# Splitting the x table's products by columns, K's diagonals ahead of the first statistics, and transform tables loaded behind the last gather, in a one-layer vision tower

## The chip, the cores and the metric

One core of one Trainium2 chip runs the whole kernel. The metric is the device time of one launch in microseconds, and lower is better. Times come from repeated launches; the profile is of one further execution of the same program.

## The reference

The kernel computes three levels of patch tokens of eight 64 x 64 images, fused to 256 tokens of width 192, adds a class token, then a long-convolution layer and a mixture-of-experts layer, each on a layer norm and with a residual. Cut to what matters here:

```
# tokens: pixels (or 2x2, 4x4 patches) gathered along a Hilbert curve, 16 to a token
outs = [gather(x, idx_p).reshape(B, n, 16*p*p*3) @ W_p.T + b_p for p in (1, 2, 4)]
h = concat([outs[0], interp(outs[1]), interp(outs[2])]) @ Wf.T + bf      # 8 x 256 x 192
h = concat([cls_tok, h])                                                # 8 x 257 x 192

# long convolution with a kernel K made of 64 complex exponentials per channel
delta = softplus(log_delta);  dA = delta[:, None] * (A_real + 1j * A_imag)
CB = C_mat * (exp(dA) - 1) / A * B_mat
K[d, l] = real(sum_n CB[d, n] * exp(dA[d, n] * l))
h = h + irfft(rfft(layernorm(h), 2L) * rfft(K, 2L))[:L]

# experts: top 2 of 8, each 192 -> 768 -> 192 with gelu
h = h + moe(layernorm(h), w_fc, w_proj, w_gate)
```

## The kernel before

**The tables for K.** The step l of K is written as 8a + b, with a from 0 to 31 and b from 0 to 7. A y table (`ytab`, 192 channels x 8 values of b) and an x table (`xtab`, 32 values of a x 192 channels) hold the exponentials, with the 64 states as real and imaginary parts on the 128 partitions. Each entry is an envelope times a sine. ScalarE writes the envelopes and sines, and VectorE multiplies them together. The x table is made in four parts `k` of 8 values of a (`XP`); `part_done(k)` (lines 973 to 977) waits for the envelope and the sine of its part and multiplies 8 x 192 = 1536 columns in place. K itself is 48 products (`NG`), one for each group of 4 channels (`CG`), over all 32 values of a, with the 32 rows of a group's output in one of four strips of PSUM (lines 1447 to 1455); the profile counts two matmuls for each. A product of the group's 4 channels with each other gives more than is wanted, so VectorE picks out the diagonals (`kd`, lines 1042 to 1049, four instructions with the constant `cmask`), TensorE regroups them (L1464), ScalarE copies the result (L743), and TensorE transforms it (L1473) to `khat`.

**The tokens.** POOL gathers pixels with indirect DMAs: 8 for level 1, and 16 for each half of level 0 (`raw0`, line 598, semaphore `raw0_in[half]`). ScalarE's `by_image(half)` (L723) waits for all 16 of a half and sorts them by image, TensorE's `turn_level0(half)` (L1410) turns them, ScalarE's `turned` copies them back (L730), and `fused(half)` (L1424) makes the tokens of 128 positions for all eight images, in pairs of images, which ScalarE copies to `h` (L756).

**The first norm.** VectorE makes the statistics of the first half's 8 rows (`bn_stats` L1036, `bn_aggr` L1039), adds epsilon (`root("half")`, L1016), and POOL raises to the power -1/2 (L605). The second half follows in pairs of images (`first_stats(c)`, L1055 and on); `first_norm(0)` (L1008) normalises the first pair on VectorE into `u`. POOL takes the roots in order: the half's, then the pairs'.

**The transforms.** `transform(c)` on TensorE (L1487) takes a pair of `u` with the table `fwd`; VectorE multiplies by `khat` (L1135 and on) and `inverse(c)` (L1533) takes the table `inv`. The first transform waits for `four_in`, which counts four loads: `fwd` and `inv` (512 KB each) and the two gate weights `wga`, `wgb`.

**Weight bounds.** In between, TensorE takes 18 pieces of 512 KB of the expert weights (`bounds(n)`, L1377, 8 matmuls each), loaded into four rooms by SP (L520); the load of piece n waits until TensorE has taken piece n - 4.

**Order.** Each engine runs one list written out by hand; nothing is planned at run time. The lists around the change are: for SP, all 18 bound pieces, then fwd, inv, then the gate weights, then (much later) the expert weights; for POOL, the gathers one after another, then the roots; for VectorE, the y table, `z_shared`, the sum into `zt` (L1026, which waits for ScalarE), the four x products, the first half's statistics and root, K's diagonals, then the second half; for TensorE, `fused(0)`, bound pieces 14 and 15, K, `turn_level0(1)`, bound pieces 16 and 17, the regrouping, `fused(1)`, K's transform, `transform(0)`. The experts' 40 blocks follow from about 160 us to the end.

## Time and profile before

| | |
|---|---|
| median of 3 runs | 335.48 us |
| lowest, highest | 333.14, 336.66 us |
| the profiled execution, its own time | 335.33 us |
| its span in the trace | 333.5 us |
| TensorE, VectorE, ScalarE, POOL busy | 85%, 68%, 53%, 52% of the span |

The span runs from the first to the last instruction of the trace; 1.83 us of the profiled execution's own time lie around it. All positions are microseconds from the start of the span. PE is TensorE, PEld its weight loads, DVE is VectorE, ACT ScalarE, POOL GpSimd, and SP the engine that issues most DMAs; SPq marks an issue. The granted clock is TensorE's, as a share of its full speed.

### The profile page before, as it was taken

To read this page: it belongs to the slowest core of one execution; us is meant where nothing else is said; L and a number is where in the kernel's file an instruction comes from. 1 tells how busy PE (TensorE), PEld (TensorE's weight loads), DVE (VectorE), ACT (ScalarE), POOL (GpSimd) and SP (SyncE) were. 2 spreads that over 40 slices of the span, in tenths; PEclk is the share of its full clock that TensorE was granted. 3 is DMA by queue.
4 is the path that set the end of the run, shared out by engine and by line. 5 is a ranking of instruction groups with operands and counts; after the bars stand their busy time and mean duration, and the time that the engine had idled before them with its cause. 6 is when DMAs were issued, how large, how long until landed. Compare 5 with 4: busy or idle time off the path is not lost.

```text
span 333.5 us, 7370 instructions
## 1 busy us (share of the span) xinstructions
PE 282.4 (85%) x2480; PEld 219.0 (66%) x2480; DVE 227.0 (68%) x518; ACT 176.5 (53%) x271; POOL 173.6 (52%) x149
## 2 busy tenths in 40 slices
PE   0295999799999998148798999999999999999950
PEld 0295858695555655147576788888878888877840
DVE  3899998759979956999898944444455544544430
ACT  5899975245243477920688744444444444444420
POOL 4777777202020336205377666666666667666431
PEclk9996569799999999757999999999999999999995
DMA  6878276600055503663995223232332323322200
GB/s 187 278 159 326 70 256 222 242 2 0 3 169 162 143 24 104 183 198 87 326 343 112 31 41 52 42 51 44 52 50 36 43 43 46 53 42 26 23 0 0
DMA packets 22960, 35.59 MB, mean 107 GB/s; under 512 B 5206, under 2 KB 16332, under 8 KB 22926
## 3 DMA queue, kind: packets, MB, share of 16 engines
q1 hardware_dynamic: 13262, 26.77, 25.1%
q0 software_dynamic: 8960, 7.25, 14.1%
q10 hardware_dynamic: 704, 1.10, 1.0%
q8 instruction: 23, 0.38, 0.5%
q14 instruction: 11, 0.09, 0.1%
HBM read 29.52 MB, written 7.16 MB: 110 GB/s over the span
## 4 chain that ended last, share of the span: by engine, by line
PE 72%; ACT 9%; DMA 7%; DVE 6%; issue 3%; SPq 1%; POOL 1%; POOLq 0%; DVEq 0%
PE ps L1620 19%; PE ps L1635 11%; PE ps L1643 7%; PE ps L1533 6%; PE ps L1487 6%; PE ps L1630 6%; ACT wroom L678 2%; ACT wroom L689 2%; PE ps L1612 2%; DMA sroom<-x_rows,idx 2%; DMA sroom<-a_imag 2%; DMA out<-sroom,idx 2%; PE ps L1377 2%; DMA uroom<-w_proj 1%; PE ps L1452 1%
## 5 line engine op out<-in xcount | busy, mean ns | idle before, releaser
L638 POOL DMA_INDIRECT out<-sroom,idx x40 | 64.3, 1607 | 50.9 <-DVE sroom L1319 29.7
L1620 PE MATMUL ps<-wroom,sroom 128*128 x400 | 71.6, 326 | 3.6 <-issue 2.7
L1326 DVE SCALAR_TENSOR_TENSOR sroom<-ps,wsc,sroom 128x768 f16<-128x768 f32 x40 | 40.7, 1016 | 37.5 <-ACT sroom L890 37.5
L890 ACT ACTIVATE sroom<-ps,wsc 128x768 f16<-128x768 f32 x40 | 36.0, 901 | 50.3 <-PE ps L1643 50.3
L629 POOL DMA_INDIRECT sroom<-x_rows,idx x40 | 46.4, 1161 | 29.8 <-DVE idx L1294 17.9
L886 ACT ACTIVATE sroom<-ps,wsc 128x768 f32<-128x768 f32 x40 | 36.1, 902 | 42.4 <-PE ps L1620 42.4
L1620 PEld LDWEIGHTS ps<-wroom,sroom 128*128 128x128 f16 x400 | 38.3, 98 | 26.5 <-issue 5.4
L1635 PE MATMUL ps<-wroom,sroom 128*128 x480 | 46.5, 247 | 0.2 <-DVE sroom L1326 0.2
L605 POOL TENSOR_TENSOR rstd<-veps,mhalf 128x2 f32<-128x2 f32 (+3 forms) x11 | 10.4, 944 | 56.5 <-DVE veps L1016 56.5
L598 POOL DMA_INDIRECT sroom<-px,id_sb x32 | 34.6, 1081 | 9.8 <-issue 9.8
L1635 PEld LDWEIGHTS ps<-wroom,sroom 128*128 128x128 f16 x480 | 37.3, 97 | 3.4 <-issue 0.5
L1319 DVE TENSOR_SCALAR sroom<-ps,gate 128x192 f32<-128x192 f32 x40 | 16.7, 418 | 31.1 <-PE ps L1635 28.2
L1643 PE MATMUL ps<-cst,sroom 128*128 128x128 f32 x240 | 32.7, 273 | 0.0
L1630 PE MATMUL ps<-wroom,sroom 128*128 x240 | 26.6, 246 | 1.1 <-ACT sroom L890 1.1
L1643 PEld LDWEIGHTS ps<-cst,sroom 128*128 128x128 f32 x240 | 26.4, 141 | 0.0
L1533 PE MATMUL ps<-sroom,inv_sb 128*128 128x384 f32 x64 | 21.6, 489 | 0.0
L1487 PE MATMUL ps<-uroom,fwd_sb 128*128 128x384 f32 x64 | 21.4, 488 | 0.0
L1366 PE MATMUL ps<-wroom,sroom 128*48 128x128 f32 x64 | 8.9, 306 | 14.5 <-DVE wroom L951 14.5
L1630 PEld LDWEIGHTS ps<-wroom,sroom 128*128 128x128 f16 x240 | 19.5, 98 | 1.6 <-issue 1.3
L1366 PEld LDWEIGHTS ps<-wroom,sroom 128*48 128x48 f32 x64 | 8.4, 139 | 14.7 <-issue 14.4
L1487 PEld LDWEIGHTS ps<-uroom,fwd_sb 128*128 128x128 f32 x64 | 12.0, 190 | 8.3 <-issue 0.3
L1533 PEld LDWEIGHTS ps<-sroom,inv_sb 128*128 128x128 f32 x64 | 11.8, 190 | 8.1 <-issue 0.7
(275 smaller groups left out, 480.1 us busy)
## 6 DMA issues: line engine op xcount, KB each, us to landing
stage<-w_fc SPq DMA_DIRECT2D x5, 512.0 KB, 4.4
stage<-w_proj SPq DMA_DIRECT2D x5, 512.0 KB, 5.4
stage<-w_proj SPq DMA_DIRECT2D x4, 576.0 KB, 5.4
uroom<-w_fc SPq DMA_DIRECT2D x4, 512.0 KB, 5.9
uroom<-w_proj SPq DMA_DIRECT2D x4, 512.0 KB, 4.9
x_rows<-sroom SPq DMA_DIRECT2D x2, 800.0 KB
sroom<-w_fc SPq DMA_DIRECT2D x4, 384.0 KB, 4.6
sroom<-w_fc SPq DMA_DIRECT2D x8, 192.0 KB, 4.7
```

What stands on the lines that cost most here:

```text
L598: nc.gpsimd.indirect_dma_start(raw0[:, half, g * B * 3:(g + 1) * B * 3], None, t["px0"], bass.IndirectOffsetOnAxis(ap=id0[:, half * GP + g ...
L629: nc.gpsimd.indirect_dma_start(xs[:, r, :], None, x_rows, bass.IndirectOffsetOnAxis(ap=idx[:, i:i + 1].bitcast(U32), axis=0), bounds_check ...
L638: nc.gpsimd.indirect_dma_start(out_rows, bass.IndirectOffsetOnAxis(ap=idx[:, i:i + 1].bitcast(U32), axis=0), o_sb[:, i % O_RING, :], None, ...
L886: nc.scalar.activation(hs[:, par].rearrange("p (k n) -> p k n", k=2), ps[:, 0:2, 0:H // 2], ACT.Gelu_apprx_tanh, scale=fc_back).then_inc(h ...
L890: nc.scalar.activation(hh[:, par].rearrange("p (k n) -> p k n", k=2), ps[:, 2:4, 0:H // 2], ACT.Copy, scale=h_scale).then_inc(hh_ready, 1)
L1326: v.scalar_tensor_tensor(out=hl[:, par].rearrange("p (k n) -> p k n", k=2), in0=ps[:, 2:4, 0:H // 2], scalar=h_scale, in1=hh[:, par].rearr ...
L1487: ins = mm(ps[:, 2 * f + k, 0:2 * D], lhsT=fwd[:, m, kt * P:(kt + 1) * P], rhs=u[:, m, 2 * c:2 * c + 2, :], start=m == 0, stop=m == 1)
L1533: ins = mm(ps[:, y_bank(c) + lt, 0:2 * D], lhsT=inv[:, kt, lt * P:(lt + 1) * P], rhs=yhat[:, kt, 2 * c:2 * c + 2, :], start=kt == 0, stop= ...
L1620: ins = mm(ps[:, half, 0:H // 2], lhsT=x3[:, par, x * P:(x + 1) * P], rhs=fc16[:, bass.ds(e * H + (w * N_FC + half * (H // 2)), H // 2)], ...
L1630: mm(ps[:, 5 + par, 0:D], lhsT=hh[:, par, k * P:(k + 1) * P], rhs=pj16[:, bass.ds(e * HT * D + (N_PJ + k * D), D)], start=k == 0, stop=False)
L1635: ins = mm(ps[:, 5 + par, 0:D], lhsT=hidden[:, par, k * P:(k + 1) * P], rhs=pj16[:, bass.ds(e * HT * D + k * D, D)], start=False, stop=k = ...
L1643: ins = nc.tensor.transpose(ps[:, 2 + k // 3, (k % 3) * P:(k % 3 + 1) * P], hs[:, par, k * P:(k + 1) * P], ident)
```

## The change

The x table's products are split by columns: the first 36 groups (144 channels, `first_cols`) and the last 12 (48 channels, `last_cols`). VectorE makes the last columns of parts 0 and 1 ahead of the sum into `zt`, then after it the first columns of all four parts, then the last columns of parts 2 and 3: eight instructions for four. TensorE starts K when six of the eight are counted and waits for eight before group 36. By VectorE's order the six are the two small ones of parts 0 and 1 and the four large ones. VectorE's work on K's diagonals stands ahead of the first half's statistics. SP waits for all 16 gathers of level 0's second half before it issues `fwd`, `inv` and the gate weights.

```
--- before.py
+++ after.py
@@ -68,6 +68,7 @@
 UNITS = 3 * NE
 UNIT_ROOM = [0, 0, 1, 0, 2, 1, 0, 2]
 READY_UNITS = 11
+FIRST_GROUPS = 36
 
 
 def units_beside(i):
@@ -530,6 +531,7 @@
             sp.dma_start(fwd_k[:, :, :], t["fwd_k"]).then_inc(fk_in, 16)
             for n in range(8, 2 * BOUND_PIECES):
                 bound_load(n)
+            sp.wait_ge(raw0_in[1], 16 * GP)
             sp.dma_start(fwd[:, :, :], t["fwd"]).then_inc(four_in, 16)
             sp.dma_start(inv[:, :, :], t["inv"]).then_inc(four_in, 16)
             sp.wait_ge(gate_zero, 2)
@@ -970,11 +972,13 @@
                     dve.wait_ge(t2_sb, 1)
                 fraction(xe[k], whole_turns(4 if k < 2 else 0, XP, D), xfrac_ready, k + 1)
 
-            def part_done(k):
+            def part_done(k, cols):
                 dve.wait_ge(xenv_ready, k + 1)
                 dve.wait_ge(xsin_ready, k + 1)
-                v.tensor_tensor(xtab[:, k * XP:(k + 1) * XP], xtab[:, k * XP:(k + 1) * XP], xe[k],
-                                ALU.mult).then_inc(xtab_ready, 1)
+                part = xtab[:, k * XP:(k + 1) * XP, cols]
+                v.tensor_tensor(part, part, xe[k][:, :, cols], ALU.mult).then_inc(xtab_ready, 1)
+
+            first_cols, last_cols = slice(0, CG * FIRST_GROUPS), slice(CG * FIRST_GROUPS, D)
 
             for k in range(TA // XP):
                 part(k)
@@ -1020,17 +1024,27 @@
 
             dve.wait_ge(zs_ps, 1)
             v.tensor_copy(z_shared[ROW0:P, :], ps[ROW0:P, 6, 0:D]).then_inc(zs_sb, 1)
+            part_done(0, last_cols)
+            part_done(1, last_cols)
             dve.wait_ge(zs_sb, 1)
             dve.wait_ge(z_ps, 1)
             dve.wait_ge(z_sb, 1)
             v.tensor_tensor(zt[ROW0:P].rearrange("p (g b) d -> p g b d", b=2),
                             ps[ROW0:P, 0:4, 0:2 * D].rearrange("p g (b d) -> p g b d", b=2),
                             bc(bc(z_shared[ROW0:P, :], 1, 2), 1, 4), ALU.add).then_inc(z_sb, 1)
-            part_done(0)
-            part_done(1)
-            part_done(2)
-            part_done(3)
-
+            for k in range(4):
+                part_done(k, first_cols)
+            part_done(2, last_cols)
+            part_done(3, last_cols)
+
+            dve.wait_ge(kps_ready, 1)
+            k_all = pf[:, 2048:2048 + D * TB].rearrange("p (g a c) -> p g a c", c=CG, a=TA)
+            own.link(v.tensor_scalar(kd, k_all[:, :, :, 0], C["cmask"][:, 0:1], None, ALU.mult))
+            for c in range(1, CG - 1):
+                own.link(v.scalar_tensor_tensor(out=kd, in0=k_all[:, :, :, c], scalar=C["cmask"][:, c:c + 1], in1=kd,
+                                                op0=ALU.mult, op1=ALU.add))
+            v.scalar_tensor_tensor(out=kd, in0=k_all[:, :, :, CG - 1], scalar=C["cmask"][:, CG - 1:CG], in1=kd,
+                                   op0=ALU.mult, op1=ALU.add).then_inc(ksb_ready, 1)
             for b in range(B):
                 dve.wait_ge(h_sb, b // 2 + 1)
                 own.inc(v.bn_stats(stats[:, b], h[:, 0, b]))
@@ -1039,14 +1053,6 @@
                 own.inc(v.bn_aggr(mv[:, b], stats[:, b]))
             own.sync()
             half_root = root("half")
-            dve.wait_ge(kps_ready, 1)
-            k_all = pf[:, 2048:2048 + D * TB].rearrange("p (g a c) -> p g a c", c=CG, a=TA)
-            own.link(v.tensor_scalar(kd, k_all[:, :, :, 0], C["cmask"][:, 0:1], None, ALU.mult))
-            for c in range(1, CG - 1):
-                own.link(v.scalar_tensor_tensor(out=kd, in0=k_all[:, :, :, c], scalar=C["cmask"][:, c:c + 1], in1=kd,
-                                                op0=ALU.mult, op1=ALU.add))
-            v.scalar_tensor_tensor(out=kd, in0=k_all[:, :, :, CG - 1], scalar=C["cmask"][:, CG - 1:CG], in1=kd,
-                                   op0=ALU.mult, op1=ALU.add).then_inc(ksb_ready, 1)
 
             def first_stats(c):
 
@@ -1445,9 +1451,11 @@
             for n in range(14, 16):
                 bounds(n)
             pe.wait_ge(ytab_ready, 1)
-            pe.wait_ge(xtab_ready, 4)
+            pe.wait_ge(xtab_ready, 6)
             pe.wait_ge(zs_sb, 1)
             for g in range(NG):
+                if g == FIRST_GROUPS:
+                    pe.wait_ge(xtab_ready, 8)
                 rows, at = TA * (g % 4), 2048 + (g // 4) * P
                 ins = mm(pf[rows:rows + TA, at:at + P],
                          lhsT=ytab[:, 0, CG * g:CG * g + CG, :].rearrange("p c b -> p (c b)"),
```

## Rows read from the trace of the kernel before

**Rows 1.** The chain of waits, 53 to 83 us: start us, us, what.
```profile
59.64 1.85 issue
61.48 4.49 PE ps L1452 x96
65.98 1.88 PE ps L1410 x16
67.86 1.02 PE ps L1377 x16
68.88 0.96 PE ps L1464 x93
69.84 2.80 PE ps L1424 x16
72.64 2.60 PE ps L1473 x16
75.24 5.16 PE ps L1487 x16
```

**Rows 2.** Timeline of TensorE: start, us, instruction, idle before it.
```profile
59.00 0.63 PE L1377 MATMUL ps<-uroom 128*128 128x128 bf16 x8 [0.71 <-DMA uroom<-w_proj]
```

**Rows 3.** Timeline of VectorE, 52 to 78 us.
```profile
52.83 1.76 DVE L1026 TENSOR_TENSOR sroom<-ps,sroom 64x1536 f32<-64x1536 f32 x1 [1.04 <-ACT sroom L717]
54.62 6.76 DVE L976 TENSOR_TENSOR wroom<-wroom 128x1536 f32<-128x1536 f32 x4
61.30 2.17 DVE L1036 BATCH_NORM_STATS2 stats<-hroom 128x6 f32<-128x192 f32 x8
...
64.18 0.17 DVE L1016 TENSOR_SCALAR veps<-mv 128x8 f32<-128x8 f32 x1
66.04 0.62 DVE L1044 TENSOR_SCALAR wroom<-ps,cst 128x384 f32<-128x384 f32 x1 [1.68 <-PE ps L1452]
...
68.00 0.62 DVE L1048 SCALAR_TENSOR_TENSOR wroom<-ps,cst,wroom 128x384 f32<-128x384 f32 x1
71.25 0.62 DVE L1055 BATCH_NORM_STATS2 stats<-hroom 128x6 f32<-128x192 f32 x2 [2.64 <-ACT hroom L756]
...
73.17 1.25 DVE L1008 TENSOR_SCALAR uroom<-hroom,mv,rstd 128x192 f32<-128x192 f32 x4 [0.82 <-POOL rstd L605]
...
77.93 0.56 DVE L1135 TENSOR_TENSOR sroom<-ps,khat 128x384 f32<-128x384 f32 x1 [0.21 <-PE ps L1487]
```

**Rows 4.** Busy us (instructions) in stretches, granted clock, DMA share, GB/s.
```profile
61.00:62.00 1.00, 0.52 (x20) 0.55 (x24) 1.00 (x4) 0.00 (x0) 0.00 (x0) 0.97 1.05 413
62.00:63.00 1.00, 1.00 (x28) 1.00 (x21) 1.00 (x5) 0.00 (x0) 0.00 (x0) 0.50 1.03 393
65.00:66.00 1.00, 1.00 (x29) 0.80 (x22) 0.00 (x0) 0.00 (x0) 1.00 (x1) 0.83 0.02 8
```

**Rows 5.** Timeline of ScalarE, 63 to 65 us.
```profile
63.59 0.60 ACT L723 ACTIVATE hroom<-sroom 128x384 f32<-128x384 f32 x1 [3.81 <-DMA sroom<-px,id_sb]
```

**Rows 6.** Timeline of POOL, 57 to 73 us.
```profile
57.50 1.37 POOL L598 DMA_INDIRECT sroom<-px,id_sb  x1 [0.30 <-issue]
64.51 1.68 POOL L605 TENSOR_TENSOR rstd<-veps,mhalf 128x8 f32<-128x8 f32 x1 [5.65 <-DVE veps L1016]
72.44 0.70 POOL L605 TENSOR_TENSOR rstd<-veps,mhalf 128x2 f32<-128x2 f32 x1 [6.25 <-DVE veps L1016]
```

**Rows 7.** DMA queues, 62 to 63 us: packets, MB, share of 16 engines.
```profile
q0 software_dynamic: 31, 0.01, 4.5%
```

**Rows 8.** The expert loop's gathers (line 629).
```profile
DMA to landing us min/median/max: 2.2/2.7/7.4
```

**Rows 9.** SP's issue of fwd; then the last gate weight, KB, us to landing.
```profile
55.47 0.77 SPq L533 DMA_DIRECT2D fwd_sb<-fwd  x1
...
wgb<-w_gate SPq DMA_DIRECT2D x1, 2.0 KB, 7.8
```

**Rows 10.** VectorE's waits, whole span: us in total, times, longest us.
```profile
DVE hroom L1149 <- PE ps L1533: 3.3, 3, 1.6
```

More of the change, by code:

```diff
@@ L70 @@
 READY_UNITS = 11
+FIRST_GROUPS = 36
 def units_beside(i):
@@ L532, in _ @@
                 bound_load(n)
+            sp.wait_ge(raw0_in[1], 16 * GP)
             sp.dma_start(fwd[:, :, :], t["fwd"]).then_inc(four_in, 16)
@@ L971, in part, with part_done @@
                 fraction(xe[k], whole_turns(4 if k < 2 else 0, XP, D), xfrac_ready, k + 1)
-            def part_done(k):
+            def part_done(k, cols):
                 dve.wait_ge(xenv_ready, k + 1)
                 dve.wait_ge(xsin_ready, k + 1)
-                v.tensor_tensor(xtab[:, k * XP:(k + 1) * XP], xtab[:, k * XP:(k + 1) * XP], xe[k],
-                                ALU.mult).then_inc(xtab_ready, 1)
+                part = xtab[:, k * XP:(k + 1) * XP, cols]
+                v.tensor_tensor(part, part, xe[k][:, :, cols], ALU.mult).then_inc(xtab_ready, 1)
+            first_cols, last_cols = slice(0, CG * FIRST_GROUPS), slice(CG * FIRST_GROUPS, D)
             for k in range(TA // XP):
@@ L1022, in _ @@
             v.tensor_copy(z_shared[ROW0:P, :], ps[ROW0:P, 6, 0:D]).then_inc(zs_sb, 1)
+            part_done(0, last_cols)
+            part_done(1, last_cols)
             dve.wait_ge(zs_sb, 1)
@@ L1028, in _ @@
                             bc(bc(z_shared[ROW0:P, :], 1, 2), 1, 4), ALU.add).then_inc(z_sb, 1)
-            part_done(0)
-            part_done(1)
-            part_done(2)
-            part_done(3)
+            for k in range(4):
+                part_done(k, first_cols)
+            part_done(2, last_cols)
+            part_done(3, last_cols)
+            dve.wait_ge(kps_ready, 1)
+            k_all = pf[:, 2048:2048 + D * TB].rearrange("p (g a c) -> p g a c", c=CG, a=TA)
+            own.link(v.tensor_scalar(kd, k_all[:, :, :, 0], C["cmask"][:, 0:1], None, ALU.mult))
+            for c in range(1, CG - 1):
+                own.link(v.scalar_tensor_tensor(out=kd, in0=k_all[:, :, :, c], scalar=C["cmask"][:, c:c + 1], in1=kd,
+                                                op0=ALU.mult, op1=ALU.add))
+            v.scalar_tensor_tensor(out=kd, in0=k_all[:, :, :, CG - 1], scalar=C["cmask"][:, CG - 1:CG], in1=kd,
+                                   op0=ALU.mult, op1=ALU.add).then_inc(ksb_ready, 1)
             for b in range(B):
@@ L1041, in _ @@
             half_root = root("half")
-            dve.wait_ge(kps_ready, 1)
-            k_all = pf[:, 2048:2048 + D * TB].rearrange("p (g a c) -> p g a c", c=CG, a=TA)
-            own.link(v.tensor_scalar(kd, k_all[:, :, :, 0], C["cmask"][:, 0:1], None, ALU.mult))
-            for c in range(1, CG - 1):
-                own.link(v.scalar_tensor_tensor(out=kd, in0=k_all[:, :, :, c], scalar=C["cmask"][:, c:c + 1], in1=kd,
-                                                op0=ALU.mult, op1=ALU.add))
-            v.scalar_tensor_tensor(out=kd, in0=k_all[:, :, :, CG - 1], scalar=C["cmask"][:, CG - 1:CG], in1=kd,
-                                   op0=ALU.mult, op1=ALU.add).then_inc(ksb_ready, 1)
             def first_stats(c):
@@ L1447, in _ @@
             pe.wait_ge(ytab_ready, 1)
-            pe.wait_ge(xtab_ready, 4)
+            pe.wait_ge(xtab_ready, 6)
             pe.wait_ge(zs_sb, 1)
             for g in range(NG):
+                if g == FIRST_GROUPS:
+                    pe.wait_ge(xtab_ready, 8)
                 rows, at = TA * (g % 4), 2048 + (g // 4) * P
```

## The prediction

> **What bounds the kernel now.** I read the chain of work that ended last first, to see in which stretch the edits lie and who sets the end there. From 61.48 us on it is TensorE, in one unbroken file: the 96 matmuls of the K product (4.49 us), the turning of the second half's level 0 (1.88), two weight-bound pieces (1.02), the regrouping of K's diagonals (0.96), the second half of the fused product (2.80), K's transform (2.60), and the first forward transform at 75.24 [rows 1]. Ahead of that file stands the one hole of the stretch: TensorE has finished its bound piece at 59.63 and starts K at 61.48. The chain calls it "issue", because no wait shows there, so I looked for the operand that came last. In VectorE's timeline the four products that make the x table run from 54.62 to 61.38 [rows 3], and K waits for all four (xtab_ready 4). The hole is VectorE's.
>
> Next the clock. The granted clock is 0.97 of full in 61 to 62, 0.50 in 62 to 63, and 0.83 in 65 to 66 [rows 4]. Read as two levels (2.4 and 1.2 GHz), it fell at 61.94 and rose at 65.34. TensorE had stood still for 1.85 us just before [rows 1], and for 0.71 us before bound piece 15, which waited for its load until 59.00 [rows 2]. So K spends 3.40 of its 4.49 us at half rate; at full rate the same work is 1.09 + 3.40/2 = 2.79 us, an estimate from these rows.
>
> Last, what stands close behind TensorE once K is earlier. The turning behind K reads a ScalarE copy that waited 3.81 us for the last gather and ran from 63.59 to 64.19 [rows 5]. That gather was issued on POOL's queue from 57.50 to 58.87 [rows 6], so it landed 4.65 us after POOL was done with it. VectorE stands idle 1.68 us before K's diagonals and 2.64 before the second half's statistics [rows 3].
>
> **The x products.** Each of four products over 1536 columns becomes one over 1152 (36 groups of 4 channels for 8 steps) and one over 384. One instruction of 1536 columns takes 1.76 us, one of 384 takes 0.56, and four in a row take 6.76, so that neighbours overlap by (4 x 1.76 - 6.76)/3 = 0.09 [rows 3]. On the line between the two sizes, 1152 columns are 0.56 + 768 x 1.20/1152 = 1.36 us, paced 1.27; the small ones are paced 0.47. No row shows such a product on a slice of longer rows; the pace should be bounded by these rows and perhaps 0.1 us above them. Two small ones go before L1026, where VectorE idles 1.04 us for ScalarE [rows 3]: 0.47 + 0.56 = 1.03. They are hidden; were that cover gone, they would cost 0.94. Then 54.62 + 3 x 1.27 + 1.36 = 59.79, and with the 0.10 seen between product and K, K starts at 59.89, 1.59 us earlier. TensorE is free at 59.63, so bound piece 15 is not in the way, but only by 0.26. The two small products left end near 60.7; TensorE comes to group 36 at 59.89 + 0.75 x 2.79 = 61.98 and finds them ready. The added wait costs nothing or a few hundredths.
>
> **The clock under K.** The idle ahead of K shrinks from 1.85 to 0.26 us. Bounds for K's length: 4.49 (the clock falls as before) and 2.79. I take 2.79: the hole that went before the fall is nearly gone, and K by itself, without a hole, brought the clock back up even at half rate [rows 4]. K then ends at 62.68 instead of 65.97.
>
> **The tables and the last gather.** SP now holds the fwd and inv loads until all 16 gathers of the second half have landed. Queued behind that wait on SP are fwd, inv and the two gate weights, later the expert weights (which wait for far later events anyway); the bound pieces are issued ahead of it. In 62 to 63 the DMA engines are full (share 1.03, 393 GB/s) [rows 4], and 31 packets of POOL's queue are still moving there, up to 4 us after POOL's last issue [rows 7]. Four bound pieces and two tables are six transfers of 512 KB. At 393 GB/s a piece is 1.33 us, so without the tables the engines are free 2.7 us earlier, near 60.8 if they were full until the gather was there. An unloaded gather's nearest row is the expert loop's, 2.7 us at the median from issue to landing [rows 8]: 57.50 + 2.7 = 60.2 is the lower end, 63.5 (no change) the upper. I take 61.5, just behind the drained traffic; ScalarE's copy is then ready at 62.2, and the turning starts behind K at 62.7. The rival below has the other end.
>
> The Trainium skill, "DMA: Bandwidth & Descriptors", section on queues, rings and completion order, says that an engine alternates between the queues it has work for, packet by packet. By that rule the tables, which lie in SP's own queue, would not be what holds the gather back, and the move would bring nothing there. By it the sum would come out at the first rival's time. The row of 31 packets so late speaks rather for a delay under load, but cannot say which load.
>
> Do the tables come too late? The issue of fwd takes SP 0.77 us, the costliest of the four, and the last gate weight landed 7.8 us after its issue, under load [rows 9]. From a gather at 61.5, three issues of 0.77 and then 7.8 us make 71.6 at the worst; with 1 MB at 393 GB/s (2.7 us) and the 2.7 us of an unloaded gather for latency it is near 67. TensorE wants them at 72.3. I cost this at nothing; its other end is the third rival.
>
> **K's diagonals ahead of the statistics.** Before, the first half's statistics (61.30 to 64.35) filled VectorE's wait for K; the diagonals took 66.04 to 68.62 [rows 3]. Now the diagonals follow K at once, as before, 2.65 us after its end: 62.68 + 2.65 = 65.33. TensorE meanwhile turns (1.88) and takes two bound pieces (1.02), 2.90 together, so it regroups at 62.68 + 0.05 + 2.90 = 65.6 and is not held. The statistics (3.05 us) now stand behind the diagonals and end at 68.35. The fused product starts at 66.6 and its first ScalarE copy is there 1.41 later (69.84 [rows 1] to 71.25 [rows 3]), at 68.0, so the statistics hold the second half's first pair by 0.35. Then POOL matters: the half's root is 1.68 us there, the pair's 0.70 [rows 6]. The half's root runs 68.5 to 70.2; the pair's root, asked for at 69.4, runs to 70.9; the four normalisations take 1.25 [rows 3]: u is ready at 72.2. TensorE has K's transform done at 66.6 + 2.80 + 2.60 = 72.0. So the forward transform starts at 72.25: measured from K's end it is 9.6 us instead of 9.27. This part of the change alone costs 0.3 us.
>
> **The sum.** -1.59 (K starts earlier) - 1.70 (K at full clock) + 0.3 (root and statistics now last) = -3.0 us: 72.25 for 75.24. VectorE's own gain behind this is smaller: the first normalisation, 4.76 before the first product, moves from 73.17 to 70.95, so the products start 2.2 to 2.4 earlier, 0.6 to 0.8 short of TensorE's gain. VectorE waited for TensorE's inverse transforms 3.3 us in three waits [rows 10], which take that up, and TensorE's file of transforms runs on. Nothing later has a fixed time; the expert weight loads wait for events of this file. The span's end moves by the same amount: 335.33 for the profiled execution gives 332.3. The runs shown have their median at 335.48, 0.15 above it, and spread over 3.5 us; part of that spread may be whether the clock fell under K. I forecast **332.4 us**, 0.9% faster.
>
> **Rivals.**
> First, the gather lands at 63.5 as before. ScalarE's copy ends at 64.19, the turning starts at 64.2, and the rest of TensorE's file (9.26 us) sets the transform at 73.5: gain 1.75, 333.6 us. For it: the bound pieces, or POOL's own work, may be what makes it late, and not the tables. Against: the engines are full just until the gather is there. (The rule of the Trainium skill above leads to this time.) The new hole of 1.5 us could cost up to 1.7 more by the clock, then 335.3. Chance 0.16.
>
> Second, the clock falls under K all the same. K takes 4.49 from 59.89 and ends at 64.38; gain 1.59 less 0.3 and little else: 334.0; if it falls later and stays down under the turning, 333.6. For it: holes of 0.7 and 0.26 us remain, and the fall need not be K's hole alone. Chance 0.17.
>
> Third, on the slower side: the tables. If the gather keeps its 63.5, SP issues fwd at 63.6 and the last gate weight 2.3 later, at 65.9; with the loaded row's 7.8 it lands at 73.7. It costs against before from the point where the gather lands later than 65.1, so that the tables come after 75.24. TensorE then stands still for over 3 us ahead of its transforms, and a clock fallen for 3.4 us adds 1.7: 75.5 + 1.7 - 75.2 = 2.0, about 337.3 us. Against: in the row the 7.8 stands behind 3 MB of other traffic that is gone by then. Chance 0.04.
>
> The remaining 0.63 is the forecast's. A change that does not do what it says would be a K that waits for xtab_ready 8 in effect, since the split products are slower on slices: over 0.3 us each it joins the second rival's time.
>
> **How the numbers follow.** About 1% (3.35 us, below 332.1) is what a measurement of this kernel can tell from no change, and the forecast lies just inside it. Around 332.4 I allow 1.4 us for the spread of the runs. Of the forecast's 0.63 some 0.38 falls beyond 1%, and of the rivals 0.02: faster 0.40, same 0.56, slower 0.04. The range leaves out the third rival and the bad end of the first: 331.0 to 334.6.
>
> **What would show it.** Right: K starts within 0.3 us of TensorE's last bound piece near 59.9; granted clock 1.00 through 60 to 66; K in 2.8 us; ScalarE's second level-0 copy starts near 61.6 behind a wait of about 2 us; the first forward transform at 72.3, its last releaser POOL's root by way of VectorE. Wrong: a K of over 4 us, a hole between K and the turning, a wait for the fwd tile before the transform, or VectorE's wait for the x tables growing.

## The result, and the profile after

| | before | changed |
|---|---|---|
| median of 19 runs each | 334.93 us | 333.53 us |
| lowest, highest | 333.14, 336.66 | 332.80, 335.18 |
| the profiled execution, its own time | 335.33 | 333.28 |
| its span | 333.5 | 331.5 |

The ratio is 0.9965, 95% interval 0.9949 to 0.9982: faster by 0.35%, some 1.2 us by the ratio and 1.4 by the medians, where 3.0 were forecast. The two profiled executions differ by 2.05 us. A position in the trace shifts by some tenths with the start of a launch, so below I count from the last instruction of the y table on VectorE: it starts at 50.89 in the profile of before and at 51.30 in this one. The two lines of before that this needs, from the timelines of VectorE and TensorE:

```profile
50.89 0.50 DVE L1003 TENSOR_TENSOR sroom<-sroom,wroom 128x192 f32<-128x192 f32 x1
```

```profile
75.08 5.32 PE L1487 MATMUL ps<-uroom,fwd_sb 128*128 128x384 f32 x16
```

"Behind the y table" means behind that start, and the first forward transform stands there for the whole stretch.

The chain of waits after, the lines that answer to [rows 1] (start us, us, what):

```profile
58.92 1.44 issue
60.36 2.83 PE ps L1460 x96
63.19 1.88 PE ps L1416 x16
65.06 1.03 PE ps L1383 x16
66.09 0.96 PE ps L1472 x93
67.05 2.80 PE ps L1430 x16
69.85 2.60 PE ps L1481 x16
72.45 0.24 issue
72.69 5.40 PE ps L1495 x16
```

VectorE's timeline after, for [rows 3]:

```profile
51.30 0.52 DVE L1007 TENSOR_TENSOR sroom<-sroom,wroom 128x192 f32<-128x192 f32 x1
...
52.24 1.03 DVE L979 TENSOR_TENSOR wroom<-wroom 128x384 f32<-128x384 f32 x2
53.30 1.76 DVE L1032 TENSOR_TENSOR sroom<-ps,sroom 64x1536 f32<-64x1536 f32 x1
55.09 6.10 DVE L979 TENSOR_TENSOR wroom<-wroom 128x1152 f32<-128x1152 f32 x6
63.24 0.62 DVE L1042 TENSOR_SCALAR wroom<-ps,cst 128x384 f32<-128x384 f32 x1 [2.05 <-PE ps L1460]
...
65.20 0.62 DVE L1046 SCALAR_TENSOR_TENSOR wroom<-ps,cst,wroom 128x384 f32<-128x384 f32 x1
...
71.34 1.25 DVE L1012 TENSOR_SCALAR uroom<-hroom,mv,rstd 128x192 f32<-128x192 f32 x4 [1.54 <-POOL rstd L607]
...
75.79 0.55 DVE L1141 TENSOR_TENSOR sroom<-ps,khat 128x384 f32<-128x384 f32 x1
```

ScalarE's copy of the second half of level 0 after, for [rows 5], then two stretches after, for [rows 4] (the third number from the end is the granted clock):

```profile
61.24 0.60 ACT L725 ACTIVATE hroom<-sroom 128x384 f32<-128x384 f32 x1 [1.14 <-DMA sroom<-px,id_sb]
```

```profile
61.00:62.00 1.00, 1.00 (x46) 1.00 (x41) 0.19 (x1) 0.60 (x1) 0.00 (x0) 1.00 0.06 16
62.00:63.00 1.00, 1.00 (x44) 0.92 (x35) 0.00 (x0) 0.00 (x0) 0.00 (x0) 1.00 0.83 143
```

In this pair of executions most steps up to the first transform can be found as forecast. The six products behind the sum take 6.10 us (4 x 1.27 + 2 x 0.47 + 0.09 = 6.11 was the working), the two small ones 1.03. K takes 2.83 us at granted clock 1.00 instead of 4.49. The copy behind the last gather starts at 61.24. K's diagonals follow K at once (63.24 to 65.82), and from K's start to the first transform there are 12.33 us (2.79 + 9.6 was the working), with a wait of 0.24 for `u`. The transform is at 72.69, 2.55 us earlier, or 2.80 counted from the y table: 24.19 before, 21.39 after (in TensorE's timeline the transform of before starts at 75.08; the chain counts it from the end of the step ahead). VectorE's first product behind it starts at 75.79 for 77.93, 2.14 earlier (2.2 to 2.4 was the working).

Two things in the pair are not as forecast. TensorE stands still for 1.44 us ahead of K, where 0.26 was worked out. And the end does not move with the transform: from there to the end of the span 258.4 us were needed before and 258.8 after, and together with the y table's later start (0.41) this leaves 2.0 us of the 2.80, which is the 2.05 by which the times differ.

So the pair shows most of the forecast, and the 19 runs show less: their median lies inside the range given, 331.0 to 334.6, but the gain is less than half of the one forecast. The question for the experiments is which of the terms are there in other executions of before.

### The profile page after: what moved, and what is told of

The parts are those of the page before. It is cut to its first block, busy times and chain, and to the rows that moved or that the text cites. A ratio compares the mean times of both kernels' runs of the same rounds, so it can differ in the third digit from the quotient of the medians.

```text
span 331.5 us, 7378 instructions
## 1 busy us (share of the span) xinstructions
PE 278.6 (84%) x2480; PEld 216.7 (65%) x2480; DVE 227.2 (69%) x522; ACT 176.3 (53%) x271; POOL 173.3 (52%) x149
## 4 chain that ended last, share of the span: by engine, by line
PE 72%; ACT 9%; DVE 6%; DMA 5%; issue 4%; SPq 1%; POOL 1%; POOLq 0%; DVEq 0%
PE ps L1628 19%; PE ps L1643 12%; PE ps L1651 8%; PE ps L1495 6%; PE ps L1541 6%; PE ps L1638 6%; ACT wroom L680 2%; ACT wroom L691 2%; PE ps L1620 2%; DMA sroom<-x_rows,idx 2%; DMA sroom<-a_imag 2%; PE ps L1430 2%; DMA out<-sroom,idx 2%; PE ps L1383 2%; PE ps L1416 1%
## 5 line engine op out<-in xcount | busy, mean ns | idle before, releaser
L631 POOL DMA_INDIRECT sroom<-x_rows,idx x40 | 45.5, 1138 | 29.8 <-DVE idx L1300 17.9
L1628 PEld LDWEIGHTS ps<-wroom,sroom 128*128 128x128 f16 x400 | 38.4, 98 | 26.2 <-issue 5.1
L1372 PE MATMUL ps<-wroom,sroom 128*48 128x128 f32 x64 | 9.7, 324 | 14.8 <-DVE wroom L953 14.8
L1372 PEld LDWEIGHTS ps<-wroom,sroom 128*48 128x48 f32 x64 | 9.1, 149 | 15.2 <-issue 14.8
```

Source lines behind the costliest of these rows:

```text
L631: nc.gpsimd.indirect_dma_start(xs[:, r, :], None, x_rows, bass.IndirectOffsetOnAxis(ap=idx[:, i:i + 1].bitcast(U32), axis=0), bounds_check ...
L1628: ins = mm(ps[:, half, 0:H // 2], lhsT=x3[:, par, x * P:(x + 1) * P], rhs=fc16[:, bass.ds(e * H + (w * N_FC + half * (H // 2)), H // 2)], ...
```

## Experiments

Times are medians; each ratio is to the kernel before, run on the same chip at the same time. "(n)" is the number of runs.

**before_filled**: the hole ahead of K filled in the kernel before.

```diff
+            pe.wait_ge(zs_sb, 1)
+            for _ in range(6):
+                mm(ps[:, 6, 0:P], lhsT=ident, rhs=ident, start=True, stop=True)
             pe.wait_ge(ytab_ready, 1)
             pe.wait_ge(xtab_ready, 4)
```

> The kernel before, with six 128 x 128 fp32 products of the identity (result unused, about 1.4 us) put into TensorE's hole ahead of K; the output is the same. Theory A: in most executions of before the clock does not fall under K at all, and the profiled one was unlucky, so the hole costs nothing by the clock: ratio 0.999 to 1.001, and the per-run times spread as before. Theory B: the fall under K is usual in before, and the changed kernel wins it but loses over 1 us elsewhere: here the fillers alone should bring 1.5 to 1.7 us, ratio 0.995. Trace by both: K in 2.8 us.

Measured 334.99 (12), ratio 0.9985, 0.9956 to 1.0014. K takes 2.83 us and gives nothing away, yet the first transform stands 23.69 behind the y table. TensorE's timeline shows why (start, us, instruction, idle before it):

```profile
65.59 1.92 PE L1410 MATMUL ps<-cst,hroom 128*48 128x128 f32 x16 [1.71 <-ACT hroom L723]
```

K's gain goes into a new wait of 1.71 us for the last gather. The clock's term of 1.70 is not to be had while the gather lands this late. It lands later here than in the profile of before: ScalarE's copy starts at 64.86, 13.82 us behind the y table, where it was 12.70 there. In that profile a K at full rate would have ended near 64.3, when the copy (64.19) was just done. The trace shows what a late gather can take back, not that it would have done so there.

**split_only** (the change without its edits to SP's list and to K's diagonals), **tables_only** (SP's wait alone) and **split_tables** (the change without the diagonals' move).

```diff
# tables_only, and in split_tables too
+            sp.wait_ge(raw0_in[1], 16 * GP)
             sp.dma_start(fwd[:, :, :], t["fwd"]).then_inc(four_in, 16)
# split_only and split_tables: part_done(k, cols), its order and TensorE's two waits as in the change
```

> Only the x products are split and K begins on three quarters; diagonals and tables as before. K starts about 1.6 us earlier (near 59.9 plus the launch's offset). Theory A: without the fall K ends near 62.7, and the turning behind it then waits for the last gather, to 64.2, where it stood in most executions of before anyway: gain 0 to 0.2 us, ratio 0.9995. Theory B: the split alone keeps the clock up, gain 1.7 us, ratio 0.995.

> Only SP's wait for the last gather ahead of the table loads. The gather lands 2 us earlier, near 61.5, as in the changed kernel, but K starts at 61.5 as before. Theory A and B: nothing to gain, ratio 0.999 to 1.001, as K's end (64.3 at full clock, 66.0 at half) is later than the gather in either; a table in the way would be seen as a wait ahead of the first transform.

> Split and tables, with the statistics ahead of K's diagonals as before. VectorE's statistics end near 63.8, the diagonals near 66.4 instead of 65.3, so TensorE regroups 0.8 later than in the changed kernel: first transform near 72.8 against 72.25 there. Theory A: gain over before 0.8 us, ratio 0.9975. Theory B: ratio 0.993 to 0.998, by the clock.

Measured: split_only 334.78 (12), ratio 0.9985, 0.9956 to 1.0014; tables_only 334.87 (12), 0.9992, 0.9959 to 1.0025; split_tables 335.24 (12), 0.9996, 0.9968 to 1.0023. None of the three is clear of no change. In split_only ScalarE's copy waits as long as in before_filled:

```profile
64.58 0.59 ACT L724 ACTIVATE hroom<-sroom 128x384 f32<-128x384 f32 x1 [4.74 <-DMA sroom<-px,id_sb]
```

The turning behind K waits for it on TensorE:

```profile
65.31 1.92 PE L1415 MATMUL ps<-cst,hroom 128*48 128x128 f32 x16 [2.39 <-ACT hroom L724]
```

Its first transform is 23.41 behind the y table: the split has moved K, and the gather has kept the end. In tables_only the surprise is the other way round. Timelines of VectorE and TensorE:

```profile
50.92 0.52 DVE L1004 TENSOR_TENSOR sroom<-sroom,wroom 128x192 f32<-128x192 f32 x1
...
51.86 1.76 DVE L1027 TENSOR_TENSOR sroom<-ps,sroom 64x1536 f32<-64x1536 f32 x1
53.66 6.77 DVE L977 TENSOR_TENSOR wroom<-wroom 128x1536 f32<-128x1536 f32 x4
```

```profile
60.52 2.83 PE L1453 MATMUL ps<-wroom 128*32 128x128 f32 x96 [3.04 <-issue]
...
72.45 5.32 PE L1488 MATMUL ps<-uroom,fwd_sb 128*128 128x384 f32 x16
```

The sum into `zt` does not wait for ScalarE at all (1.04 us before), the x products start 0.96 earlier for it, K runs at full rate behind a hole of 3.04 us, and the first transform is 21.53 behind the y table, without the split and almost level with the changed kernel. The trace is of the fastest of the 12 runs (333.02); a median of 334.87 says that most executions of this kernel are not like it.

**after_again** (the changed kernel), **lasts_behind**, **stats_first**, and **before_look1** (the kernel before).

```diff
# lasts_behind, against the changed kernel
-            part_done(0, last_cols)
-            part_done(1, last_cols)
...
-            part_done(2, last_cols)
-            part_done(3, last_cols)
+            for k in range(4):
+                part_done(k, last_cols)
...
-            pe.wait_ge(xtab_ready, 6)
+            pe.wait_ge(xtab_ready, 4)
# stats_first, against the changed kernel
+            for b in range(B):
+                dve.wait_ge(h_sb, b // 2 + 1)
+                own.inc(v.bn_stats(stats[:, b], h[:, 0, b]))
             dve.wait_ge(kps_ready, 1)
...
-            for b in range(B):
-                dve.wait_ge(h_sb, b // 2 + 1)
-                own.inc(v.bn_stats(stats[:, b], h[:, 0, b]))
```

> The changed kernel once more, beside the two below on one chip. Positions are counted from the last instruction of the y table, since the start of the launch shifts by some tenths. Theory A (K at full rate in most executions of before too; there the gather sets the turning): K starts 9.05 us and the first transform 21.4 us behind the y table, against 23.4 to 23.7 in kernels whose gather is late; ratio 0.993 to 0.997. Theory B (the clock under K is the gain): a ratio of 0.991 and at times a fall in the changed kernel.

> The changed kernel with all four small x products behind the four large ones; K begins at count 4. Theory C: the two small products ahead of the sum into zt are hidden only in executions where TensorE was at half rate before it, as in the profile of before (1.04 us idle); elsewhere they cost up to 1 us. Then K starts 8.0 us behind the y table where zt's operands are early and 9.0 where they are late, instead of always 9.05, and the first transform follows 20.4 to 21.4 us behind it: gain over the changed kernel 0.3 to 0.9 us, ratio to before 0.990 to 0.996. Rival: the gather (near 61.9 with ScalarE's copy) takes K's place, K's earlier end stands in a new wait ahead of the turning, and nothing changes.

> The changed kernel with the eight bn_stats of the first half ahead of VectorE's wait for K, and the aggregates and the root behind K's diagonals. They fit the 2.05 us that VectorE waited there, nearly (2.17), so the diagonals are 0.1 late and the half's root is asked for 2.1 us earlier. Theory A: the first transform no longer waits for u (0.24 us in the changed kernel) and starts right behind K's transform: 0.1 to 0.2 us of gain over the changed kernel, not to be seen in the ratio. Rival: the diagonals become late enough to hold the regrouping, and it is 0.1 to 0.3 slower.

> The kernel before, unchanged, one more look. Theory A: K in 2.8 us at full clock, and a wait of 0 to 0.8 us for ScalarE's copy of the last gather ahead of the turning; the first transform 23.4 to 23.8 us behind the y table. Theory B: a fall of the clock under K, K in over 4 us, as in the first profile (24.2).

Measured: after_again 333.81 (12), ratio 0.9974, 0.9954 to 0.9994; lasts_behind 332.98 (8), 0.9933, 0.9905 to 0.9961; stats_first 334.12 (12), 0.9975, 0.9955 to 0.9995. before_look1 is one execution of 333.28 us, as fast as the changed kernel's profiled one. SP's, VectorE's, ScalarE's and TensorE's timelines of it:

```profile
52.66 0.44 SPq L533 DMA_DIRECT2D fwd_sb<-fwd  x1
```

```profile
50.99 0.50 DVE L1003 TENSOR_TENSOR sroom<-sroom,wroom 128x192 f32<-128x192 f32 x1
...
51.93 1.76 DVE L1026 TENSOR_TENSOR sroom<-ps,sroom 64x1536 f32<-64x1536 f32 x1
```

```profile
61.82 0.61 ACT L723 ACTIVATE hroom<-sroom 128x384 f32<-128x384 f32 x1 [3.09 <-DMA sroom<-px,id_sb]
```

```profile
60.58 2.83 PE L1452 MATMUL ps<-wroom 128*32 128x128 f32 x96 [3.04 <-issue]
...
72.50 5.32 PE L1487 MATMUL ps<-uroom,fwd_sb 128*128 128x384 f32 x16
```

The kernel before by itself has an execution in which fwd is issued at 52.66 and not 55.47, the sum is not held, the gather's copy starts at 61.82, K runs at full rate, and the first transform stands 21.51 behind the y table. What differs ahead of all this is TensorE's clock. Two stretches of this trace, then two of the first profile of before:

```profile
36.00:38.00 2.00, 2.00 (x12) 1.84 (x12) 1.97 (x2) 1.99 (x3) 1.70 (x2) 0.50 0.09 12
44.00:46.00 2.00, 2.00 (x26) 1.50 (x25) 2.00 (x2) 2.00 (x3) 1.70 (x2) 1.00 0.83 192
```

```profile
36.00:38.00 2.00, 2.00 (x11) 1.78 (x11) 1.97 (x2) 1.99 (x3) 1.68 (x2) 0.50 0.09 12
44.00:46.00 2.00, 2.00 (x13) 1.07 (x12) 2.00 (x2) 0.99 (x3) 1.69 (x2) 0.50 0.44 155
```

In before_look1 the clock is full again at 44; in the first profile it is still at half. By the change of level it came back at 38.6 here and at 48.3 there, though the program is the same. Behind an early return, TensorE takes the bound pieces sooner, SP's loads of the next ones and of the tables run up to 3 us ahead, and ScalarE has `zt`'s first operand before VectorE asks for it. I call the two modes early and late. after_again and lasts_behind were caught in the late mode (48.4 and 48.3), and there the gather's copy starts at 61.91 and 61.97, against 63.59 to 64.86 in the late traces with the tables in the way (before, before_filled, split_only):

```profile
61.91 0.60 ACT L725 ACTIVATE hroom<-sroom 128x384 f32<-128x384 f32 x1 [2.08 <-DMA sroom<-px,id_sb]
```

TensorE's timeline of after_again:

```profile
59.99 2.83 PE L1460 MATMUL ps<-wroom 128*32 128x128 f32 x96 [0.48 <-issue]
...
72.31 5.40 PE L1495 MATMUL ps<-uroom,fwd_sb 128*128 128x384 f32 x16 [0.24 <-issue]
```

This is the closest comparison with split_only. Both are in the late mode and start K 9.05 us behind the y table. With the tables out of the way (and the diagonals first) the wait of 2.39 us ahead of the turning is gone, and the first transform stands at 21.37 instead of 23.41.

stats_first shows what the early mode can cost the split. TensorE's fused product (start, us, idle before it):

```profile
54.83 5.46 PE L1430 MATMUL ps<-sroom 128*128 128x192 f32 x16 [2.87 <-issue]
```

The small products hold the sum, TensorE's hole ahead of the fused product is 2.87 us instead of the 1.53 of before_look1, and the clock falls in it: granted 0.50 from 54.0 to 60.8. K starts 10.48 behind the y table instead of 9.05. From K's start to the first transform there are 12.10 us where the changed kernel has 12.33, without a wait for `u`: 0.23 us in this one trace, and in the median it is not to be seen.

**warm_before**, **warm_after**, **warm_lasts**: an attempt to have the early mode always.

```diff
+            def warm(n):
+                for _ in range(n):
+                    mm(ps[:, 7, 2 * P:3 * P], lhsT=ident, rhs=ident, start=False, stop=False)
+            warm(11)
             pe.wait_ge(tokw_in, 16 * TOKEN_LOADS)
...
                          rhs=t2[:, q, :, gg * 16:(gg + 1) * 16], start=g == 0, stop=g == GP - 1)
+                if g % 2:
+                    warm(1)
```

> The kernel before, with 11 fp32 products of the identity in TensorE's hole of 3.8 us before 29 us and one behind every second of the 16 y2 products (results unused, output the same), meant to bring the full clock back early. Theory D: before runs in two modes. Where the clock is back by 39 us (second look), TensorE takes the bound pieces early, SP's loads run some 3 us ahead, the gather is there at 61.8, the sum into zt does not wait, and the first transform comes 21.5 us behind the y table; where it is back only at 48 us, it comes 23.7 to 24.2 behind. Here it should always be the early mode: clock back by 41 us, transform 21.5 behind, ratio to before 0.993 to 0.997. Theory A alone (no modes; the gather always late): no change, 0.999 to 1.001.

> The changed kernel with the same products. Theory D: in the early mode the change has little to bring: K starts 9.05 us behind the y table instead of 9.6, and the diagonals' order costs 0.3, so it stands within 0.3 us of warm_before, if it isn't slower: the small products ahead of zt hold the fused product by 1.05 us, TensorE's hole there is 3 us instead of 1.5, and a fall of the clock in it costs up to 2.6 us. Theory A: it beats warm_before as the change beats before, by 0.003.

> The version with all small products behind the large ones, with the same products on TensorE. Theory C and D: K starts 8.0 us behind the y table, the turning waits for the gather or not at all, first transform 20.4 to 21.2 behind; ratio to warm_before 0.997 to 0.9985, ratio to before 0.990 to 0.994. Rival: as warm_after.

> The kernel before, unchanged, a third look. Theory D: one of the two modes, told by when the clock is back (about 39 or 48 us), with the first transform 21.5 or at least 23.4 us behind the y table to match. A late clock with an early transform, or the reverse, would speak against it.

Measured: warm_before 336.12 (12), ratio 1.0039, 1.0005 to 1.0073; warm_after 335.10 (12), 0.9981, 0.9956 to 1.0007; warm_lasts 333.95 (13), 0.9961, 0.9936 to 0.9986. This missed its aim: in warm_before the clock fell later (33.6) and was back at 43.8, too late for the early mode, and it fell again under K (4.23 us). In warm_after it was at half from 50.5 to 57.4, and ScalarE's part of `zt` came 2.89 us late. Single executions of the three lay at 338 to 341 us, and warm_lasts' trace is of one of them (339.79 us): its clock was at half from 49.5 to 59.7, and ScalarE's part of `zt` came 5.14 us late. I draw no conclusion on the modes from the three. before_look2, one execution of 333.22 us, is the early mode again: clock back at 38.4, first transform 21.53 behind the y table.

**tables_early**, **lasts_early**, **lasts_again** (lasts_behind once more), **after_look1**.

```diff
# tables_early against before; lasts_early against lasts_behind, whose wait goes too
             sp.dma_start(fwd_k[:, :, :], t["fwd_k"]).then_inc(fk_in, 16)
+            sp.dma_start(fwd[:, :, :], t["fwd"]).then_inc(four_in, 16)
+            sp.dma_start(inv[:, :, :], t["inv"]).then_inc(four_in, 16)
             for n in range(8, 2 * BOUND_PIECES):
                 bound_load(n)
-            sp.dma_start(fwd[:, :, :], t["fwd"]).then_inc(four_in, 16)
-            sp.dma_start(inv[:, :, :], t["inv"]).then_inc(four_in, 16)
```

> The kernel before with the fwd and inv loads right behind fwd_k, near 27 us, ahead of the last ten bound pieces, instead of behind all of them; nothing else. The DMA engines are nearly idle from 34 to 39 us. If the tables' traffic is what delays the last gather, it lands near 61 to 62 in both modes, and in the late mode the turning follows K at once: first transform 23.0 behind the y table instead of 23.4 to 23.8, ratio 0.997 to 0.999. If the bound pieces delay it, it lands at 63.5 or later in the late mode and nothing changes.

> All small x products behind the large ones, diagonals first as in the changed kernel, and the tables early instead of behind the gather. Expected as lasts_behind, K starting 8.0 to 8.8 us behind the y table and the first transform 20.4 to 21.1, ratio 0.990 to 0.995; the same as lasts_again within 0.3 us. Rival: the tables ahead of the bound pieces make these late, TensorE waits for them ahead of zt, and it is slower by up to 2.6 us.

> The version with the small x products behind the large ones once more. Theory C holds if it is again 0.5 to 1.0 us faster than the changed kernel: ratio to before 0.992 to 0.995. If 0.9933 was chance, it comes back to 0.9965 or so.

> The changed kernel, one more look. Theory D: in the late mode the first transform comes 21.4 us behind the y table. In the early mode there is a hole of 3 us ahead of the fused product; where the clock falls in it, the fused product takes 4.4 to 5.5 us instead of 2.8 and the first transform comes 22.4 to 22.6 behind.

Measured: tables_early 335.37 (12), ratio 1.0014, 0.9984 to 1.0043; lasts_early 332.61 (6), 0.9929, 0.9901 to 0.9957; lasts_again 333.38 (12), 0.9947, 0.9927 to 0.9968. tables_early was caught in the early mode (clock back at 40.1). It had the gather's copy at 60.97, and the clock fell under K:

```profile
60.61 4.47 PE L1452 MATMUL ps<-wroom 128*32 128x128 f32 x96 [3.04 <-issue]
...
74.17 5.32 PE L1487 MATMUL ps<-uroom,fwd_sb 128*128 128x384 f32 x16
```

lasts_again was caught in the early mode, VectorE and TensorE:

```profile
50.92 0.53 DVE L1007 TENSOR_TENSOR sroom<-sroom,wroom 128x192 f32<-128x192 f32 x1
...
51.88 1.76 DVE L1030 TENSOR_TENSOR sroom<-ps,sroom 64x1536 f32<-64x1536 f32 x1
53.67 7.04 DVE L979 TENSOR_TENSOR wroom<-wroom 128x1152 f32<-128x1152 f32 x8
```

```profile
53.74 2.84 PE L1428 MATMUL ps<-sroom 128*128 128x192 f32 x16 [1.91 <-issue]
...
58.94 2.83 PE L1458 MATMUL ps<-wroom 128*32 128x128 f32 x96 [1.44 <-issue]
...
71.27 5.40 PE L1493 MATMUL ps<-uroom,fwd_sb 128*128 128x384 f32 x16 [0.25 <-issue]
```

The sum is not held, the hole ahead of the fused product is short again (1.91), K starts 8.02 behind the y table and the first transform stands 20.35 behind it. lasts_early, caught in the late mode, has 21.08. after_look1, 333.52 us, is the changed kernel in the early mode with a fall ahead of K: the fused product takes 4.25 us, K starts 9.21 behind the y table, the transform 21.54, so this fall cost only 0.15.

**after_look2** and **before_look3**: one more execution of each.

> The changed kernel, a fourth look. First transform 21.4 us behind the y table in the late mode; in the early mode 21.4 without a fall ahead of K and up to 22.6 with one. From the first transform to the end 258.8 to 259.3 us, as in all others; 260 or more if the clock falls once more at the first expert blocks, as it did in three variants with the split.

> The kernel before, a fourth look. Late mode: 23.4 to 23.8 us behind the y table with K at full rate, 24.2 with a fall under it. Early mode: 21.5, or 23.2 with a fall. From the first transform to the end 258.4 to 259.3 us.

after_look2 is 333.41 us, early, without a fall, 21.38. before_look3 is 335.13 us, early, and its clock falls under K; TensorE's timeline and one stretch:

```profile
60.48 4.49 PE L1452 MATMUL ps<-wroom 128*32 128x128 f32 x96 [3.04 <-issue]
...
74.07 5.32 PE L1487 MATMUL ps<-uroom,fwd_sb 128*128 128x384 f32 x16
```

```profile
61.00:62.00 1.00, 1.00 (x28) 1.00 (x23) 1.00 (x5) 0.00 (x0) 0.00 (x0) 0.50 0.01 2
```

The eight traces of the two kernels side by side:

| execution | us | clock back | gather's copy | K starts | K takes | first transform |
|---|---|---|---|---|---|---|
| before, profile | 335.33 | 48.3 | 63.59 | 10.59 | 4.49 | 24.19 |
| before_look1 | 333.28 | 38.6 | 61.82 | 9.59 | 2.83 | 21.51 |
| before_look2 | 333.22 | 38.4 | 61.87 | 9.60 | 2.83 | 21.53 |
| before_look3 | 335.13 | 40.1 | 62.08 | 9.59 | 4.49 | 23.18 |
| changed, profile | 333.28 | 40.1 | 61.24 | 9.06 | 2.83 | 21.39 |
| after_again | 333.20 | 48.4 | 61.91 | 9.05 | 2.83 | 21.37 |
| after_look1 | 333.52 | 38.9 | 60.96 | 9.21 | 2.83 | 21.54 |
| after_look2 | 333.41 | 39.7 | 60.99 | 9.05 | 2.83 | 21.38 |

"K starts" and "first transform" count from the y table, "K takes" is a duration, and the gather's copy and the clock's return are positions in the span.

The mean of the last column is 22.60 for before and 21.42 for the changed kernel, 1.18 us apart. The means of the times, 334.24 and 333.35 us, are 0.89 apart, as the stretch from the first transform to the end takes 0.22 longer in the changed kernel (259.12 on average for 258.90). Without a fall under K and in the early mode (before_look1 and before_look2) the change brings only 0.13 at the first transform: K starts 0.54 earlier, and the new order behind it costs 0.4. In the late mode, from the profile of before to after_again, it brings 2.82 there and 2.13 in the time.

Four executions of each are few, and they are not typical of the timed runs on either side. Of 112 timed runs of before beside the variants, 13 had a mean granted clock of 0.946 or more, as before_look1 and before_look2 had (0.950 and 0.949). These lay at 332.5 to 334.1 us, where the medians of all were 334.7 to 335.2. So the fast kind is 13 of 112 there and two of four in the table. Of 31 timed runs of the changed kernel (the 19 and the 12 of after_again), 13 took 334.0 to 335.6 us, and no trace of it took more than 333.52. Four of the 13 had a mean granted clock of 0.925 or 0.926, below the 0.933 of its lowest trace. The changed kernel has slower kinds of execution that were never caught.

## Why the prediction was wrong

**The sum and its measure.** The step that failed is "The sum". It took -1.59 (K starts earlier) and -1.70 (K at full clock) in full from one profiled execution, and set that execution equal to the median. In the table of eight traces each of the two terms is worth about half of its size on average. K starts 0.75 us earlier (9.84 to 9.09 behind the y table) and takes 0.83 less (3.66 to 2.83); from K's end to the first transform 0.40 more pass (9.10 to 9.50; the sum had 0.3). That makes -1.18 for the -3.0 of the sum. The profiled execution was the slowest kind of the four seen: late mode, late gather and a fall under K at once. The remark that "part of that spread may be whether the clock fell under K" stood there, but went neither into the sum nor into the range.

A smaller part failed even for that kind. "The span's end moves by the same amount" did not hold: against 258.42 us from the first transform to the end in the profile of before, the changed kernel's four traces have 258.81 to 259.33. So the gain in time was 2.05 and 2.13 us where the transform had gained 2.8. What takes this part was not found. The other executions of before have 258.96 to 259.23, so part of it is that the profile of before had the shortest such stretch. That the median of 333.53 lies inside the range is no merit of the working.

**The clock under K** was right in mechanism and wrong in weight. In traces with the old x products and an unfilled hole (1.85 to 3.04 us) K ran at half rate in four of seven (before, before_look3, tables_early, warm_before); with the split, where the hole is 0 to 1.44 us, in none of ten, the warm ones left out. Among the four executions of before it is two of four, so the term is worth about half of 1.7 on average. And it does not simply add up: in before_filled, with the fall gone and the gather later still than in the profile, TensorE waits 1.71 us ahead of the turning, and the first transform stands at 23.69 for 24.19.

**The x products.** Sizes right to 0.01 us, the cover not. "They are hidden; were that cover gone, they would cost 0.94": it is gone in the early mode. There K starts 9.05 instead of 9.6 behind the y table, 0.54 earlier and not 1.6. Nor is TensorE's hole ahead of K down to 0.26 us: it is 1.44 in two of the changed kernel's early traces and 0.48 in its late one. The version of lasts_behind, which puts them behind, starts K at 8.02 in the early mode (1.03 before the changed kernel's 9.05) and 8.78 in the late one, and its median is 0.8 us below after_again's on the same chip; the intervals of the two overlap slightly (up to 0.9961, from 0.9954), and lasts_again's 0.9947 points the same way without being clear of the changed kernel's 0.9965.

**The tables and the gather.** The mechanism was right, and worth more than the prediction gave it. In the late mode the gather's copy goes from 63.59 to 64.86 down to 61.9, and without it neither K's earlier start (split_only) nor its full rate (before_filled) brings more than 0.8 us at the first transform. In the early mode it is at 61.8 to 62.1 already and the edit has next to nothing to win. The edit by itself was never traced in the late mode (tables_only and tables_early were both caught in the early one), and their medians show no gain.

The first rival's total of 333.6 us lies beside the measured 333.53, but by chance: its step, a gather that keeps its 63.5, is in no trace of the changed kernel (60.96 to 61.91). The rule of the Trainium skill that led to it ("DMA: Bandwidth & Descriptors", queues, rings and completion order: an engine alternates between its queues packet by packet) did not give the gather's time. With the tables out of SP's queue in that stretch, moved behind the gather or far ahead, the gather on POOL's queue was read 1.8 to 2.6 us sooner after its issue in the late mode. The tables themselves were never late; the slower rival did not show.

**Diagonals and statistics.** Nearly as worked out: 9.50 us from K's end to the first transform (9.6), 0.24 of it a wait for `u` (0.25). Before it were 9.1 by TensorE's timeline and not 9.27, so the price is 0.4 and not 0.3. Whether the move pays against the split and the tables without it was not measured on its own. In split_tables (22.43 against 21.4) TensorE's regrouping waited 1.23 us for the diagonals. But its statistics had waited 0.56 for ScalarE behind the fall of the clock ahead of K, so only 0.3 to 0.9 us of the difference can be the order's.

**The second rival** (a fall all the same) did happen, but ahead of K and not under it: the hole of 2.2 to 3.2 us that the small products leave ahead of the fused product in the early mode had a fall in or behind it in three of five early traces with the small products in front (split_tables, stats_first, after_look1). Its price ran from 0.15 to 1.2 us.

**What stays open.** That the clock comes back near 39 or near 48 us was seen and not caused, as the warm kernels failed, so it is not shown that its return makes the modes rather than goes with them. How often each mode occurs among timed runs is only inferred from mean clocks. In three variants with the split (split_tables, stats_first, lasts_again) the clock fell once more at the first expert blocks, and from the first transform to the end 259.8 to 260.4 us passed instead of 258.4 to 259.3; in four traces of the changed kernel it did not. Whether this is what makes 13 of its 31 timed runs slower than all of its traces is unknown.

## What to carry to other kernels

Before a sum is made against one profiled execution, ask which of its terms vary from run to run: a term that hangs on a granted clock or on a cover of about a microsecond is worth its size times how often it is there. Any one of the three further traces of the unchanged kernel would have shown this here. Where several events meet at one point within 2 us (here K's end, the last gather and the clock), removing one shows the next, so the gain of a change that removes all three is not the sum of three terms. It seems better to put small pieces of work that nobody waits for yet behind the large ones rather than into a gap that exists only in some executions: the version that did so ran at ratios of 0.9933 and 0.9947, and with the tables loaded early at 0.9929 (0.9901 to 0.9957), where the change reached 0.9965 and 0.9974. Their intervals still overlap the change's own (0.9949 to 0.9982), so this is likely and not shown.

## What the runs showed of the hardware

Four executions of the same program (before) came back to full clock at 38.4 to 40.1 us in three cases and at 48.3 in one; across all traces but the warm ones the returns lie at 38.4 to 40.1 or at 47.3 to 48.4. The late execution of before took 335.33 us, with a fall under K too, and the two early ones without such a fall 333.2 and 333.3.

After holes of 3.04 us on TensorE the clock stayed full under K in three traces (before_look1, before_look2, tables_only) and fell in two (before_look3, tables_early) with the same hole, and it fell after one of 1.85 (before): the length of a hole alone did not decide.

The last gather (128 rows of 96 bytes) was read by ScalarE this long after POOL's issue of it had ended. In the late mode it was 4.7 to 5.0 us with the tables issued at 55.2 to 55.5 (before, before_filled, split_only), and 2.5 to 3.0 with none behind it on SP's queue (after_again, lasts_behind, lasts_early). In the early mode it was 2.2 to 2.6 with the tables issued from 52.3 on (before_look1, before_look2, before_look3), and 1.3 to 1.6 with none (tables_early, tables_only and three traces of the changed kernel).

The VectorE product of the x table over 1152 columns, a slice of longer rows, was paced at 1.27 us and the one over 384 at 0.47, as the line through products on whole rows gave them.
